# An earlier key split, store and load in the start of a cross-attention and feed-forward kernel

### Which function is being tuned?

```
x: (2, 1024, 256) f32; context: (2, 154, 192) f32; 16 heads of 16 channels
x = x + xattn(layernorm(x), ctx)
    q = (x @ q_w + q_b) per head;  k, v = (ctx @ kv_w + kv_b) per head
    softmax(q * scale @ k^T) @ v, then @ proj_w + proj_b
x = x + ffn(layernorm(x))
    xr, xk = mu * x + (1 - mu) * x_prev          (previous row of the sequence)
    sigmoid(xr @ W_r^T) * (square(relu(xk @ W_k^T)) @ W_v^T)
```

### What was edited?

VectorE's four operations of the key split (`ks`) move from behind the statistics of x tile 7 (`st1.7`) to directly behind the key blocks of tile 0 (`keh.0`). In SyncE's list the key store (`kst`) moves up behind the load of x tile 3, in front of tiles 4 to 7, and the key load (`kld`) moves in front of the late weights (`wl`). Neither work nor waits are added or removed.

```diff
     "DVE": """
-        mask st1.0 vp be qch qc st1.1 keh.1 keh.0 st1.2 st1.3 ve st1.4 st1.5 fx.0.0 wc fx.0.1 st1.6 fx.1.0 qr.1 fx.1.1
-        st1.7 ks qr.2 fx.2.0 fx.2.1 qr.3 fx.3.0 fx.3.1 vre qr.4 qr.5 mx.1.0 qr.6 mx.1.1 qr.7 mx.1.2 mx.1.3 mx.1.4 mx.1.5
+        mask st1.0 vp be qch qc st1.1 keh.1 keh.0 ks st1.2 st1.3 ve st1.4 st1.5 fx.0.0 wc fx.0.1 st1.6 fx.1.0 qr.1 fx.1.1
+        st1.7 qr.2 fx.2.0 fx.2.1 qr.3 fx.3.0 fx.3.1 vre qr.4 qr.5 mx.1.0 qr.6 mx.1.1 qr.7 mx.1.2 mx.1.3 mx.1.4 mx.1.5
     "SP": """
-        x.0 ctx cols wkv wq vb x.1 x.2 x.3 x.4 x.5 x.6 x.7 wl qst.1 qld.1 kst qst.2 kld qst.3 qld.2 qld.3 qst.4 qst.5
+        x.0 ctx cols wkv wq vb x.1 x.2 x.3 kst x.4 x.5 x.6 x.7 kld wl qst.1 qld.1 qst.2 qst.3 qld.2 qld.3 qst.4 qst.5
```

### What does the profiler show before the change?

How to read it: one execution, slowest core, us unless ns; L and a number is a source line. 1 busy time by engine, 2 the same in 40 slices (tenths; PEclk the granted TensorE clock), 3 DMA queues, 4 the chain that set the end, 5 groups by cost and what they waited for, 6 DMA issues and landing times.

```text
span 222.3 us, 4349 instructions
## 1 busy us (share of the span) xinstructions
PE 186.8 (84%) x1608; PEld 125.2 (56%) x1608; DVE 114.9 (52%) x284; ACT 106.9 (48%) x201; POOL 78.1 (35%) x142
## 2 busy tenths in 40 slices
PE   7889867899836798599979968999999889869391
PEld 2546545587512464377646655666785557658280
DVE  4374698211189556566667366667663351435401
ACT  2430977077250354555285544766465875134130
POOL 6974575972040022202211033423205252462402
PEclk9965999999975579769988999999999999999978
DMA  4891027799731105821582832931233224221101
GB/s 149 225 353 48 1 72 156 210 198 217 179 117 51 58 0 97 215 55 52 112 238 76 210 110 94 217 88 57 98 100 102 82 69 142 55 94 47 47 3 47
DMA packets 25403, 25.24 MB, mean 114 GB/s; under 512 B 3926, under 2 KB 24422, under 8 KB 24615
## 3 DMA queue, kind: packets, MB, share of 16 engines
q1 hardware_dynamic: 25383, 24.97, 41.6%
HBM read 15.12 MB, written 9.67 MB: 111 GB/s over the span
## 4 chain that ended last, share of the span: by engine, by line
PE 41%; DMA 28%; issue 9%; SPq 7%; DVE 7%; ACT 3%; POOL 3%; POOLq 1%; DVEq 0%; ACTq 0%
PE shared L840 12%; PE shared L849 7%; DMA q_parts_d<-qparts 6%; DMA qstack<-q_parts_d 5%; DMA qstack<-mT 5%; PE ring L1012 5%; PE ring L985 5%; PE pv L1034 4%; SPq L384 4%; DMA k_parts_d<-kparts 3%; DMA x_nat<-in_x 3%; DMA rsums_d<-rsums 2%; DVE nmax L783 2%; PE shared L946 2%; PE pv L1045 2%
## 5 line engine op out<-in xcount | busy, mean ns | idle before, releaser
L783 DVE TENSOR_REDUCE nmax<-ring 128x3 f32<-128x462 f32 (+1 forms) x84 | 46.8, 579 | 26.5 <-PE ring L985 25.3
L619 ACT ACTIVATE probs<-ring 128x512 f32<-128x512 f32 x70 | 40.3, 600 | 22.8 <-PE ring L1012 17.4
L985 PE MATMUL ring<-kstack,qstack 96*128 96x154 bf16 x224 | 32.8, 260 | 8.9 <-DVE nmax L783 7.3
L985 PEld LDWEIGHTS ring<-kstack,qstack 96*128 96x128 bf16 x224 | 19.2, 107 | 23.5 <-DVE nmax L783 13.1
L1012 PE MATMUL ring<-qstack,kstack 99*128 99x256 bf16 x112 | 24.5, 306 | 5.3 <-DMA qstack<-mT 4.3
L433 POOL TENSOR_TENSOR attn<-attn,rbc 128x512 f32<-128x512 f32 x8 | 10.1, 1268 | 44.6 <-DMA rbc<-rsums_d 44.6
L849 PE MATMUL shared<-xk,wk 128*128 128x256 f32 x64 | 17.0, 413 | 3.7 <-DVE xk L811 3.7
L451 POOL TENSOR_TENSOR x_nat<-gate,x_nat 128x512 f32<-128x512 f32 x8 | 10.3, 1289 | 24.0 <-DVE gate L818 24.0
L840 PE MATMUL shared<-wp,attn 128*128 128x256 f32 x64 | 15.7, 387 | 3.0 <-POOL attn L433 3.0
L1034 PE MATMUL pv<-probs,vmain 128*32 128x256 f32 x256 | 17.9, 400 | 0.0
L840 PE MATMUL shared<-wr,xr 128*128 128x256 f32 x64 | 16.2, 398 | 0.0
(11 more groups left out here) (107 smaller groups left out, 296.6 us busy)
## 6 DMA issues: line engine op xcount, KB each, us to landing
pv_d<-pvout SPq DMA_DIRECT2D x16, 256.0 KB, 2.5
q_parts_d<-qparts SPq DMA_DIRECT2D x7, 384.0 KB, 3.2
qstack<-q_parts_d SPq DMA_DIRECT2D x7, 384.0 KB, 5.2
x_nat<-in_x SPq DMA_DIRECT2D x8, 256.0 KB, 6.5
attn<-pv_d SPq DMA_DIRECT2D x16, 128.0 KB
rbc<-rsums_d SPq DMA_DIRECT2D x16, 128.0 KB
out_y<-x_nat SPq DMA_DIRECT2D x8, 256.0 KB, 2.2
qstack<-q_parts_d SPq DMA_DIRECT2D x7, 256.0 KB, 5.8
```

The lines of the kernel that those rows point to most:

```text
L619: nc.scalar.activation(probs[:, half, c, :, :].rearrange("p a n -> p (a n)"), sexp[n % EXP_BANKS][:, :], ACT.Exp).then_inc(exp_ok, 1)
L783: nc.vector.tensor_reduce(nmax[:, T % 2, t, h0:h0 + nh], smax[n % MAX_BANKS][:, 0:nh * CTX].rearrange("p (h n) -> p h n", n=CTX), AX_X, AL ...
L985: last = nc.tensor.matmul(smax[n % MAX_BANKS][:, k * CTX:(k + 1) * CTX], qstack[0:STACK, T % QBUFS, h0 + k, t * P:(t + 1) * P], kstack[0:S ...
```

### How fast was the old version?

| | |
|---|---|
| time, median of 2 runs | 230.85 us (229.22 to 232.49) |
| profiled execution, its own time / span | 224.13 / 222.3 us |
| TensorE, VectorE, ScalarE, GpSimd busy | 84%, 52%, 48%, 35% of the span |
| DMA busy share at 18 to 20, 20 to 24, 24 to 30, 36 to 42, 48 to 54 us | 0.02, 0.00, 0.01, 0.95, 1.06 |
| granted TensorE clock at 14 to 20, 24 to 60 us | 0.50, 1.00 |
| key split on VectorE (four operations from 30.59 us) | 0.45, 0.82, 0.48, 0.80 us |
| key evictions on ScalarE (kf) start | 8.89 and 10.25 us, 0.52 us each |
| late weights, five loads issued from 9.76 us; the last to landing | 6.4 us |
| TensorE's last query projection (tile 7) | 55.95 us, takes 1.93 us |
| first free run of row maxima on VectorE | from 64.01 us |

### Did it help?

The kernel now needs 2.5% more time.

The changed kernel takes 237.65 us (median of 11 runs, 232.66 to 240.12) against 229.89 us before (median of 10 runs, 226.75 to 232.88). The ratio is 1.0254, 95% interval 1.0184 to 1.0323: slower by about 5.8 us (0.0254 of 229.89); the interval reaches from 1.8% to 3.2%, so it is slower, and whether by more than 2% is not settled. The ratio leaves disturbed runs out, the two medians do not, and so they lie further apart. The profiled execution took 232.66 us, its span is 230.9 us (before 224.13 and 222.3).

The account below looks back on a forecast made before the run. The prediction took the first 64 us as bound by a chain alternating between compute and the DMA queue, then VectorE's row maxima as pace. Stall 6 plus low clock 2 less 5 paid back: 230.85 + 3 gives 233.9 us, range 228.0 to 239.5.

Parts of the forecast that it names:

- The split fits into idle time: VectorE's key split (2.5 us) fits into its 3.09 us of idle time before the value eviction, costing nothing there.
- The weights arrive near 31 us and shift tile 0 by 6: Late weights behind the key load land near 31 us; VectorE's halving of wv waits, moving the first tile about 6 us.
- A low clock behind the pause, 2 us: TensorE waits with the first tile; a lower granted clock behind that pause adds 2 us.
- Paid back by the shorter DMA chain, 5 us: Key transfers leave the chain of waits before VectorE's row maxima, paying back about 5 of the 8 us lost.
- The steady part unchanged: The later part, paced by VectorE's row maxima once they run freely, keeps its time.
- The free run of the row maxima: VectorE's row maxima, running freely from 64.0 us before the change, start about 3 us later.
- The way to the other side: Weights land by 27 us as loads share idle engines; stall 2 us, relieved chain brings 3 us net: 228 us.

### Why was the prediction right in its direction and half the size?

The forecast was 233.9 us, 3 us (1.3%) slower, and held a change within 2% for the likeliest; the measured ratio of 1.0254 is 5.8 us slower. The mechanism was the right one. In the one pair of profiles all three terms of the sum missed to the same side: the stall was put at 6 us and was 7.53, the stretch behind it, for a low clock, at 2 and was 2.93 (about half of it due to the stall), the gain at 5 and was 4.28.

**The main cause.** VectorE halves wv between the first two maxima of tile 0 and waits there for the late weights, which stand behind the key load in SyncE's list. It waited for them for 7.43 us. With the weights back in front of the key store, and all else as changed, the kernel took 225.53 us, 1.8% below the kernel before. With every transfer as changed, but the halving and GpSimd's residual add later in their engines' lists, it took 226.28 us. With only the residual add moved, so that VectorE still waited, it stayed at 236.00 us. The three together show that neither the split nor the early key transfers cost time, but the wait for the weights, and that VectorE's wait is enough for the whole loss.

**The split fits into idle time: right.** Of 3.09 us of idle time in front of the value eviction 0.46 were left, and with the split moved alone the kernel took 230.00 us, ratio 0.9983.

**The weights arrive near 31 us and shift tile 0 by 6: wrong, 35.1 and 7.53 measured.** This is the step that failed. The forecast's own terms (store landed at 21.5, 1.82 us of key load issues, 3.2 us of weight issues of which the last is 0.67, and 6.4 us for the last to land) add up to 32.2, not 31. Against the halving's old place at 24.82 us that is a stall of 7.4 us, close to the 7.53 measured. But the agreement is luck, because two terms were wrong and cancelled. The store took 3.30 us to land where the forecast had 5.3 (16.2 to 21.5), and the last weight took 8.65 us where it had 6.4. The rest of the way from 32.2 to 35.1 is the late start: the store was issued at 19.08 us instead of 16.2, and the first maximum, from which the stall counts, was 2.75 us late as well.

The long landing goes with the key loads issued just ahead, which were still moving: the last of them took 8.5 us to land from its issue, to about 32 us. With the key loads directly ahead the last weight took 8.6 to 8.8 us (four kernels, all with this one order of transfers), with no key load ahead 6.1 to 6.5 (four kernels, that of before among them). No run separates the key loads from the four x loads that stood ahead of them.

The Trainium skill, "DMA: Bandwidth & Descriptors", section "Issuing engines are not separate DMA queues", says that DMAs run on the same 16 engines whichever engine issues them. SyncE issues every transfer here, so no run shows that; the trace shows these engines full at 24 to 30 us in the changed kernel, with a DMA share of 1.03. The same page, "Anatomy of one DMA — SWDGE (gpsimd) path", says that a wait on a semaphore is made on the issuing sequencer, not in the DMA engines. The trace agrees for transfers that SyncE issues: SyncE issued nothing from 6.84 to 19.08 us, and the DMA share was 0.00 from 14 to 20 us with four x loads and five weight loads still to come.

**A low clock behind the pause, 2 us: right in kind, on a ground that does not carry it.** TensorE did nothing from 30 to 36 us, and the granted clock was 0.50, its lower level of 1.2 GHz, from 36 to 42. From the second maximum of tile 0 to the end of its last, 13.98 us became 16.91. The pause owns about half of that: without a pause the same stretch took 15.44 us with the weights in front of the key store (clock 0.72 between 30 and 36 us) and 15.61 with the split moved alone. So the pause itself cost about 1.4 us by this estimate, less than the 2 of the forecast. The forecast took the low clock from the 0.50 at 14 to 20 us in the kernel before. That is no example of it: TensorE was busy for all 6 us there, and its longest idle time in the 5 us ahead of them was 1.02 us. The Trainium skill, "TensorE: Matmul & The Clock Gate", Part 1, gives the half rate as the level after idle time and the full rate as that of a busy engine. The 0.50 behind the pause agrees; at 10 to 24 us of the changed kernel TensorE was busy for 13.97 of 14 us and the granted clock was 0.50 all the same, and there the measurement decides.

**Paid back by the shorter DMA chain, 5 us: 4.28 measured.** From tile 0's last maximum to the copy of tile 1's maxima 32.21 us became 27.93. With the weights in front that stretch was 27.93 us too, and with the split moved alone, where the key transfers stay late, it was 31.85. So it is what the early keys give, and it is there with or without the pause. With the keys early but behind all x loads and the weights (29.30 us in that stretch) the kernel took 225.55 us, 1.4% below before: this is the gain that the order of the change gave away.

**The steady part unchanged: right,** 150.96 and 150.63 us. In sum the forecast had 6 + 2 - 5 = 3, measured in this pair of profiles were 7.53 + 2.93 - 4.28 = 6.18. The free run of the row maxima, forecast about 3 us later, started at 73.61 us instead of 64.01, 9.6 us later; 2.75 of that are the late start.

**The way to the other side,** weights landing by 27 us and a net gain of 3 us, did not come about, but its size was fair: with the weights in front of the key store the ratio was 0.9823, about 4 us.

What stays open is how much GpSimd's wait costs by itself in time. With the halving moved behind tile 0's maxima and only GpSimd still waiting, the four runs took 226.79 to 232.93 us beside 226.95 to 233.63 for the kernel before. Only the trace puts a number on it, 4.4 us up to the copy of tile 1's maxima, hidden under VectorE's wait in the changed kernel. Open too is why the four kernels without a long pause of TensorE, which all have the split early, took about 1.5 to 2.2 us more for tile 0's later maxima than the kernel before, at a lower clock; each kernel was profiled once.

### What carries over to other kernels?

When a transfer that waits for compute moves up in an in-order issue list, all that now stands behind it is part of the price: list the loads that it passes, find the first instruction that needs each, and see what stands behind that instruction on its engine. The cheap cure can be on the other side: here a halving of 0.43 us, needed only much later, sat in front of critical maxima, and moving it and the residual add turned 2.5% slower into 1.3% faster with the same transfers. Time a load's landing by what is in flight when it is issued (6.1 to 6.5 us in the old place, 8.6 to 8.8 behind the key loads here), not by its landing in the old place. And add the terms up once more: here the slip alone was 1.2 us of a forecast of 3.

### What did the runs show of the hardware?

TensorE's start differs from profile to profile by more than the change explains. The eight key projections behind the ten warm-up matmuls took 2.93 us in the profile of the kernel before, 5.04 in that of the changed kernel and 5.36 with the split moved alone, where all transfers were as before. They start at 7.3 to 8.1 us, and the split, the first step that the change moves on a compute engine, starts past 15 us. The first maximum of tile 0 started at 24.10, 26.85 and 28.06 us in these three. In the five other kernels the eight took 4.37 to 5.36 us; each kernel was profiled once, so the spread within one kernel is not known. So 2.75 of the 8.6 us between the first two profiles are no effect of the change; the timed runs, 5.8 us apart, agree.

The granted clock of the records and the durations of the matmuls can disagree at the start. With the split moved alone the clock reads 1.00, and yet the same eight matmuls run at about half the rate of before; they took the same 5.36 us in the changed kernel with only the halving moved behind tile 0's maxima, where the clock read 0.50 at 10 to 14 us. TensorE's timeline and a window of the kernel with the split moved alone:

```profile
8.09 5.36 PE L938 MATMUL shared<-ctxT,wkv 128*128 128x308 f32 x8
```

```profile
10.00:14.00 4.00, 4.00 (x8) 1.50 (x6) 2.54 (x7) 1.03 (x3) 2.00 (x5) 1.00 1.06 361
```

Durations of equal matmuls are the safer reading there. After the start the lower level came back behind pauses: 7.12 us of idle time of TensorE in front of tile 0's second score group in the changed kernel, and that group then took 1.41 us instead of 0.80. It also came behind a pause of only 1.85 us with the weights in front and with the split alone (1.30 and 1.36 us for tile 0's third score group), while the same 1.85 us left the kernel before at 0.80 us. So the length of the last pause alone did not tell whether the clock fell.
